# Attention masks from one selector, an earlier first pair of keys, moved weight roundings, and a single stationary for the routing logits

### What does this kernel compute?

```python
h = tok(x)                                   # 16 images: 36 patches, norm, 768->256, norm, class row, positions
h = concat([h, txt], axis=1)                 # 16 x 114 x 256
h = h + attn(layernorm(h))                   # 16 heads, causal softmax, latent keys and values
h = h + ffn(layernorm(h))

# ffn, for each token t
weights = routing(x @ Wr / temperature)      # 8 experts: in-zone weights, or the best two
hid = silu(x @ Wg[e]) * (x @ Wu[e])
out = sum_e weights[e] * (hid @ Wd[e])
```

### What was edited?

Five things are changed around the routing product. The four `later` products of each image's scores go; the selector of the triangles, now `unit_s`, has its last column repeated, and the last row of each strip of `causal` is masked throughout, so that the same sixteen products give the whole mask. The keys of the first two images are scaled by ScalarE (first image) and VectorE (second), with their own semaphore, and the last patch transposes stand behind them. One GpSimd weight split waits for two embedded tiles. The roundings of expert weights in the feed-forward stage move from experts 0, 2, 4 to 0, 3, 5 (high) and 1, 3, 5 (low). The first routing product waits for an earlier pair of keys. Last, `wrh` and `wrl` become columns 0 to 7 and 32 to 39 of one stationary `wrs`: two products replace each three, the copy takes 40 rows, and a product with `fold` (two ones in each column) brings the logits back in place of the transpose.

```diff
-        wrh = sb(ctx, "wrh", [128, KT, 128], F32R)
-        wrl = sb(ctx, "wrl", [128, KT, 128], F32R)
+        wrs = sb(ctx, "wrs", [128, KT, 128], F32R)
+        wrh, wrl = wrs[:, :, 0:NE], wrs[:, :, STRIP:STRIP + NE]
+        fold = sb(ctx, "fold", [STRIP + NE, NE])
...
+            pool.memset(unit_s[:, :], 0.0).then_inc(unit_set, 1)
+            pool.wait_ge(ident_ready, 3)
+            pool.affine_select(out=triangle[0][:, :].rearrange("p (a k) -> p a k", k=STRIP),
...
+                               compare_op=ALU.is_ge, fill=MASKED, base=STRIP - 2, pattern=[[STRIP, NB], [0, STRIP]],
...
             pool.wait_ge(attw3_hi, 3)
+            pool.wait_ge(z_ready, 2)
...
-                if n in (0, 2, 4):
+                if n in (1, 3, 5):
                     weights_low(5 + n // 2)
...
+                act.copy(unit_s[strip(i), 3 * STRIP:4 * STRIP - 1],
+                         ident[strip(i), STRIP * i:STRIP * (i + 1) - 1]).then_inc(unit_set, 1)
+                act.copy(unit_s[strip(i), 0:3 * STRIP],
+                         ident[strip(i), STRIP * (i + 1) - 1:STRIP * (i + 1)].to_broadcast([STRIP, 3 * STRIP])).then_inc(unit_set, 1)
...
                 if g == 0:
                     act.wait_ge(halves_set, 2)
+                    for a in range(2):
+                        act.activation(head_keys[0][:, a, 0, :], proj_b[:, 0:TG], ACT.Identity,
+                                       scale=halves[:, a:a + 1]).then_inc(first_keys, 1)
+                    return
...
-                act.copy(lgT[:, :], proj_b[0:NE, 0:TC]).then_inc(lgT_ready, 1)
+                act.copy(lgT[:, :], proj_b[0:STRIP + NE, 0:TC]).then_inc(lgT_ready, 1)
...
             high_latents(0)
+            keys_out(0)
             patches_out(5)
-            keys_out(0)
...
-                if n in (0, 2, 4):
+                if n in (0, 3, 5):
                     weights_high(5 + n // 2)
...
+            for a in range(2):
+                dve.tensor_scalar(head_keys[0][:, a, 1, :], trans[:, TG:2 * TG], halves[:, a:a + 1], None,
+                                  ALU.mult).then_inc(first_keys, 1)
...
+                    dve.tensor_tensor(fold[:, :], ident[0:STRIP + NE, 0:NE], ident[0:STRIP + NE, STRIP:STRIP + NE],
+                                      ALU.add).then_inc(wr_ready, 1)
...
-                for i in range(NB):
-                    pe.matmul(bank(i)[0:T, 0:TC], later[strip(i), :], keys[strip(i), :].unsqueeze(1).to_broadcast([STRIP, NB, T]),
-                              start=True, stop=False, skip_group_check=True)
-                triangles(causal)
+                triangles(unit_s, causal, True)
...
             def route(c):
-                pe.wait_ge(wr_ready, 1)
+                pe.wait_ge(wr_ready, 2)
...
-                    pe.wait_ge(keys_ready, 2 * (G - 2))
+                    pe.wait_ge(keys_ready, 2 * (G - 3))
...
-                    last = three_pass(pe, proj_b[:, 0:TC], wrh[:, k, :], wrl[:, k, :], x2_chunk(x2h, k, c), x2_chunk(x2l, k, c),
-                                      k == 0, k == KT - 1)
+                    pe.matmul(proj_b[:, 0:TC], wrs[:, k, :], x2_chunk(x2h, k, c), start=(k == 0), stop=False)
+                    last = pe.matmul(proj_b[:, 0:TC], wrs[:, k, :], x2_chunk(x2l, k, c), start=False, stop=(k == KT - 1))
...
-                    last = pe.transpose(routing_bank(0 if c == 0 else 1)[0:T, at:at + NE], lgT[:, m * T:(m + 1) * T],
-                                        ident[0:NE, 0:NE])
+                    last = pe.matmul(routing_bank(0 if c == 0 else 1)[0:T, at:at + NE], lgT[:, m * T:(m + 1) * T],
+                                     fold[:, :], start=True, stop=True)
...
             project_qk(0, 0)
             project_qk(0, 1)
+            patch_transposes(5)
```

More of the change, by code:

```diff
@@ L136, in build @@
         wr_raw = sb(ctx, "wr_raw", [128, KT, NE])
-        wrh = sb(ctx, "wrh", [128, KT, 128], F32R)
-        wrl = sb(ctx, "wrl", [128, KT, 128], F32R)
+        wrs = sb(ctx, "wrs", [128, KT, 128], F32R)
+        wrh, wrl = wrs[:, :, 0:NE], wrs[:, :, STRIP:STRIP + NE]
+        fold = sb(ctx, "fold", [STRIP + NE, NE])
         temp = sb(ctx, "temp", [128, 2])
         power = sb(ctx, "power", [128, 1])
-        lgT = sb(ctx, "lgT", [NE, TC])
+        lgT = sb(ctx, "lgT", [STRIP + NE, TC])
         rt = sb(ctx, "rt", [T, 10, NI * NE])
@@ L155, in build @@
         keys_raw = sb(early, "keys_raw", [T, 128])
-        later_raw = sb(early, "later_raw", [T, 128])
         triangle = [sb(early, f"triangle{d}", [128, 128], BF16) for d in range(2)]
@@ L184, in build @@
         unit = sb(upto_attention, "unit", [128, 7 * STRIP], BF16)
-        later = sb(upto_attention, "later", [128, T], F32R)
+        unit_s = sb(upto_attention, "unit_s", [128, 7 * STRIP], BF16)
         column = sb(upto_attention, "column", [128, 2 * PT + 6])
@@ L279, in build @@
         keys_ready = sem("keys_ready")
+        first_keys = sem("first_keys")
         queries_ready = sem("queries_ready")
@@ L548, in _ @@
             pool.memset(mv[:, :, :], 1.0).then_inc(mv_set, 1)
-            pool.memset(wrh[:, :, :].bitcast(F32), 0.0).then_inc(wr_cleared, 1)
-            pool.memset(wrl[:, :, :].bitcast(F32), 0.0).then_inc(wr_cleared, 1)
+            pool.memset(wrs[:, :, :].bitcast(F32), 0.0).then_inc(wr_cleared, 1)
             pool.memset(ident[:, :], 1.0).then_inc(ones_set, 1)
@@ L562, in _ @@
             pool.memset(unit[:, :], 0.0).then_inc(unit_set, 1)
+            pool.memset(unit_s[:, :], 0.0).then_inc(unit_set, 1)
+            pool.wait_ge(ident_ready, 3)
+            pool.affine_select(out=triangle[0][:, :].rearrange("p (a k) -> p a k", k=STRIP),
+                               in_=triangle[0][:, :].rearrange("p (a k) -> p a k", k=STRIP),
+                               compare_op=ALU.is_ge, fill=MASKED, base=STRIP - 2, pattern=[[STRIP, NB], [0, STRIP]],
+                               channel_multiplier=-1).then_inc(ident_ready, 1)
             blocks = Steps(pool, blocks_set)
-            blocks(pool.memset(keys_raw[:, :], 0.0))
-            blocks.then(pool.memset(later_raw[:, :], 0.0))
+            blocks.then(pool.memset(keys_raw[:, :], 0.0))
             blocks.then(pool.memset(by_strip(keys_raw[:, :])[:, :, 0:NB], 1.0))
@@ L570, in _ @@
                 blocks.then(pool.memset(by_strip(keys_raw[first:min(first + STRIP, T), :])[:, :, NB:at + NB], BLOCKED))
-                blocks.then(pool.memset(by_strip(later_raw[0:first, :])[:, :, at:at + 1], -1.0))
             scaling = Steps(pool, pool_step)
@@ L685, in embeddings_normalised @@
                 norm(zn[t % 2][0:w, :], z[0:w, t, :], rstd, offset, Z_COL[t]).then_inc(zn_ready, 1)
-            act.wait_ge(ident_ready, 3)
-            act.wait_ge(unit_set, 1)
+            act.wait_ge(ident_ready, 4)
+            act.wait_ge(unit_set, 2)
             for i in range(NB):
                 act.copy(unit[strip(i), 3 * STRIP:4 * STRIP], ident[strip(i), strip(i)]).then_inc(unit_set, 1)
+                act.copy(unit_s[strip(i), 3 * STRIP:4 * STRIP - 1],
+                         ident[strip(i), STRIP * i:STRIP * (i + 1) - 1]).then_inc(unit_set, 1)
+                act.copy(unit_s[strip(i), 0:3 * STRIP],
+                         ident[strip(i), STRIP * (i + 1) - 1:STRIP * (i + 1)].to_broadcast([STRIP, 3 * STRIP])).then_inc(unit_set, 1)
                 act.copy(causal[strip(i), :], triangle[0][strip(i), strip(i)]).then_inc(unit_set, 1)
@@ L702, in _ @@
             act.copy(keys[:, :], trans[:, 0:T]).then_inc(blocks_ready, 1)
-            act.copy(later[:, :], trans[:, T:2 * T]).then_inc(blocks_ready, 1)
             act.wait_ge(attw_in, 16)
@@ L817, in _ @@
             act.wait_ge(wr_in, 32)
-            act.wait_ge(wr_cleared, 2)
-            act.copy(wrh[:, :, 0:NE], wr_raw[:, :, :]).then_inc(wrh_ready, 1)
+            act.wait_ge(wr_cleared, 1)
+            act.copy(wrh, wr_raw[:, :, :]).then_inc(wrh_ready, 1)
             for n in range(1, NI):
@@ L1185, in _ @@
             queries_out(0)
+            dve.wait_ge(halves_set, 2)
+            dve.wait_ge(qk_ps, 2)
+            for a in range(2):
+                dve.tensor_scalar(head_keys[0][:, a, 1, :], trans[:, TG:2 * TG], halves[:, a:a + 1], None,
+                                  ALU.mult).then_inc(first_keys, 1)
             embedding_moments(3)
@@ L1268, in _ @@
                     embedding_moments(5)
-                    dve.wait_ge(wr_cleared, 2)
+                    dve.wait_ge(wr_cleared, 1)
                     dve.wait_ge(wrh_ready, 1)
-                    dve.tensor_tensor(wrl[:, :, 0:NE], wr_raw[:, :, :], wrh[:, :, 0:NE].bitcast(F32),
-                                      ALU.subtract).then_inc(wr_ready, 1)
+                    dve.tensor_tensor(wrl, wr_raw[:, :, :], wrh.bitcast(F32), ALU.subtract).then_inc(wr_ready, 1)
+                    dve.tensor_tensor(fold[:, :], ident[0:STRIP + NE, 0:NE], ident[0:STRIP + NE, STRIP:STRIP + NE],
+                                      ALU.add).then_inc(wr_ready, 1)
```

(30 more changed lines are left out.)

### Where does the old version spend its time?

One profiled execution on the slowest core, in us unless ns is written; L12 is line 12 of the kernel. 1 busy time (PEld: TensorE's weight loads), 2 busy tenths in 40 slices (PEclk: granted clock), 3 DMA queues, 4 the chain that ended last, 5 costly groups with the idle time before them and its releaser, 6 DMA issues.

```text
span 423.6 us, 9195 instructions
## 1 busy us (share of the span) xinstructions
PE 392.6 (93%) x3677; PEld 341.1 (81%) x3677; DVE 243.8 (58%) x534; ACT 185.7 (44%) x311; POOL 153.6 (36%) x220
## 2 busy tenths in 40 slices
PE   3988998999998779989999999999999999999993
PEld 2876777777787667979999899989999999999982
DVE  4788777777767783445873255663434434444352
ACT  5334436757756545458533364232323223222230
POOL 3272214465254313655632142333323333233330
PEclk9999999999999999989999999999999999999998
DMA  7740000020221122133002112012221101122001
GB/s 204 227 148 24 13 3 23 7 77 3 76 77 34 46 76 49 44 96 99 23 22 47 24 43 68 24 23 49 37 66 31 44 24 43 25 66 46 22 1 44
DMA packets 14210, 22.21 MB, mean 52 GB/s; under 512 B 1887, under 2 KB 12331, under 8 KB 14040
## 3 DMA queue, kind: packets, MB, share of 16 engines
q1 hardware_dynamic: 14168, 21.63, 18.7%
HBM read 19.09 MB, written 1.93 MB: 50 GB/s over the span
## 4 chain that ended last, share of the span: by engine, by line
PE 72%; DVE 10%; ACT 6%; issue 3%; POOL 3%; DMA 2%; SPq 1%; POOLq 0%; DVEq 0%; ACTq 0%
PE ring L89 12%; PE ring L90 11%; PE ring L91 11%; PE proj_a L89 4%; PE proj_a L90 4%; PE proj_a L91 4%; ACT probs L764 4%; PE trans L89 3%; PE trans L91 3%; PE trans L90 3%; PE ring L1555 3%; PE psY L1568 2%; DMA praw<-in_patches 2%; DVE mx L1075 2%; PE ring L1525 2%
## 5 line engine op out<-in xcount | busy, mean ns | idle before, releaser
L657 POOL TENSOR_TENSOR hf<-sg,wu 128x456 f32<-128x456 f32 x64 | 74.6, 1171 | 147.4 <-DVE wu L1297 107.2
L89 PE MATMUL ring<-x2h,expert_w_hi 128*128 128x456 f32 x252 | 93.1, 369 | 0.0
L90 PE MATMUL ring<-x2h,expert_w_lo 128*128 128x456 f32 x252 | 92.8, 368 | 0.0
L91 PE MATMUL ring<-x2l,expert_w_hi 128*128 128x456 f32 x252 | 92.3, 366 | 0.0
L1297 DVE TENSOR_TENSOR wu<-ring,wb 128x456 f32<-128x456 f32 x63 | 39.4, 631 | 83.8 <-PE ring L91 77.3
L880 ACT ACTIVATE sg<-ring 128x456 f32<-128x456 f32 x63 | 34.6, 551 | 108.6 <-PE ring L91 108.6
L1304 DVE TENSOR_TENSOR hl<-hf,hh 128x456 fp32r<-128x456 f32 x64 | 53.4, 839 | 28.1 <-ACT hh L887 26.0
L887 ACT CAST hh<-hf 128x456 fp32r<-128x456 f32 x64 | 36.2, 572 | 37.5 <-POOL hf L657 37.3
L89 PEld LDWEIGHTS ring<-x2h,expert_w_hi 128*128 128x128 f32 x252 | 47.3, 188 | 4.8
L91 PEld LDWEIGHTS ring<-x2l,expert_w_hi 128*128 128x128 f32 x252 | 47.3, 188 | 4.8
L90 PEld LDWEIGHTS ring<-x2h,expert_w_lo 128*128 128x128 f32 x252 | 47.3, 188 | 4.4
(11 more groups left out here) (255 smaller groups left out, 700.9 us busy)
## 6 DMA issues: line engine op xcount, KB each, us to landing
wb<-routing_rows SPq DMA_DIRECT2D x32, 228.0 KB, 3.1
stage<-in_expert_weights SPq DMA_DIRECT2D x8, 768.0 KB, 4.3
out_tokens<-res SPq DMA_DIRECT2D x8, 228.0 KB
praw<-in_patches SPq DMA_DIRECT2D x5, 324.0 KB
h<-in_txt SPq DMA_DIRECT2D x2, 616.0 KB
raw<-in_attn_weights SPq DMA_DIRECT2D x1, 1024.0 KB, 13.3
wproj<-in_W_proj SPq DMA_DIRECT2D x1, 768.0 KB, 6.8
h<-emb SPq DMA_DIRECT2D x16, 36.0 KB
```

The source lines that it names most:

```text
L89: pe.matmul(out, whi, xhi, start=first, stop=False)
L90: pe.matmul(out, wlo, xhi, start=False, stop=False)
L91: return pe.matmul(out, whi, xlo, start=False, stop=last)
L657: pool.tensor_tensor(hf[m][:, :], sg[m][:, :], wu[m][:, :], ALU.mult).then_inc(hf_ready, 1)
```

### How long did it take before?

| what | before |
| --- | --- |
| median of three runs | 426.18 us |
| profiled execution, its own time | 425.33 us |
| profiled execution, span | 423.6 us |
| TensorE busy | 392.6 us (93%) |
| VectorE, ScalarE, GpSimd busy | 243.8, 185.7, 153.6 us |
| TensorE share of the chain that ended last | 72% |
| VectorE, ScalarE, GpSimd share of that chain | 10%, 6%, 3% |
| mean granted TensorE clock | 0.993 |

### What was expected?

TensorE, busy 93% of the span, was taken as the bound. Gains of 4.3 + 1.7 - 0.3 + 3 + 1 = 9.7 us, counted as 9 after new VectorE waits, gave 417.2 us, between 413.5 and 421.5.

### Faster or slower?

The kernel needs nearly the same time, 0.43% less.

| | before | after |
| --- | --- | --- |
| median (8 runs each) | 426.01 us | 423.91 us (423.07 to 424.87) |
| ratio, 95% interval | | 0.9957 (0.9941 to 0.9972) |
| profiled execution, span | 423.6 us | 422.7 us |
| TensorE busy | 392.6 us | 389.6 us |
| VectorE busy, share of the chain | 243.8 us, 10% | 249.0 us, 14% |

What follows compares the result with a forecast made beforehand.

Steps and rivals of the forecast that it cites:

- the mask: Attention scores: without the four `later` products each image saves 0.27 us, about 4.3 us for sixteen, nearly all on the path.
- the roundings: Feed-forward start: low split moved behind the second expert's `hf` ends a 1.7 us wait and slow clock; 3 us counted.
- the new routing product: Routing: one of three passes dropped, eight products of 0.21 us, 1.7 us won, less 0.3 us for `fold`.
- the keys on VectorE: First scores' 1.4 us wait for keys: work halved between two engines and placed earlier, about 1 us won.
- new waits on VectorE: Allowance for the whole kernel: 0.7 us off the summed gain of 9.7 us, leaving 9 us.
- three of the four terms: The summed gains: scores 4.3 us, routing 1.7 - 0.3 us, expert-weight split 3 us, first keys 1 us.
- the product with `fold`: Routing, bringing the logits back in place of the transpose: may cost 0.3 us in all.
- The small copies on ScalarE: Front, while the patches still come in: more such copies set against the keys' gain of about 1 us, no size given.

### Why was the prediction wrong?

The forecast was 417.2 us, 9 us faster; it is 423.9, 2.1 us faster. The direction was right, and so was where the new mask and the moved roundings win. The main cause of the small gain: the mask wins 2.3 us and not 4.3, the roundings 1.6 and not 3, and the new routing product and the keys on VectorE, which were to win 1.4 and 1, win nothing: by the traces they lose about 1.2 and 0.8 us in their own stages, and by the medians 1.0 together. The prediction took 0.7 us off for new waits on VectorE. Such waits are what failed in three of the four terms, and they took far more.

**The mask: 4.3 us predicted, 2.3 measured.** The prediction took 0.27 us from each of 16 images, "nearly all on the path, since the exponential and the maxima hang on the end of the scores". With the mask alone put into the kernel before, attention shrank by 2.29 us: nine of 15 distances between exponentials gave 0.20 to 0.27 us. The other six gave nothing, and TensorE's wait for VectorE's maxima grew from 3.2 to 4.2 us. The step that failed is that all of it lay on the path. In four of those six VectorE, still at other work such as low parts and statistics of other tokens, started the maxima that TensorE waits for there 0.38 to 0.74 us after the end of the scores; in eight of the nine that shrank it was 0.13 to 0.15 us. In another of the six no scores are made, and one stays open. The scores of the first two images stand ahead of the first exponential, and there the first maxima did not move either (10.17 us behind the token transposes before, 10.18 with the mask alone). The chain of waits of the changed kernel shows one of these places:

```profile
99.81 0.63 DVE xl L1074
100.44 0.34 DVE stats L1110
100.78 0.29 DVE mv L1010 x4
...
101.37 2.07 DVE mx L1089
...
103.58 0.47 PE ring L1569 x4
```

TensorE's scores had ended at about 100.7 us; from then to 101.37 VectorE's own queue set the start of the maxima, and the transposed scores waited for them.

**The routing: 1.4 us won predicted, 1.2 us lost measured.** Two products less for a chunk do win 2 x 0.21 = 0.41 us. But the prediction put the product with `fold` at 0.3 us more in all, and it is 0.57 us more for each chunk: it is an f32 product, recorded as two matmuls, and at 8 columns each of its eight matmuls still takes about 0.11 us. That loses 0.16 us a chunk. This term, mis-sized, is the step that failed. With the routing alone put back the kernel took 423.00 us, 0.9 less (with the keys put back as well, 0.2 less than with the keys alone), and the time from expert 6 to the last expert fell from 188.15 to 186.96 us. Two of the four returns and one of the four routing products stand there, 2 x 0.57 - 0.41 = 0.73 us of the 1.19. The most of the rest lies in experts 14 to 22, which take 60.54 to 60.56 us in four kernels with the new routing and 60.00 in the kernel before and three with the old; why, no run shows.

**The roundings: 3 us predicted, 1.6 measured.** Two kernels that both have the new mask and the old keys and routing, and differ in the moved roundings and one wait of GpSimd, took 424.56 and 422.88 us. Up to expert 5 the term came out as predicted: the second of the two gained 3.3 us there. The stall of 1.7 us at the second expert is gone, and the twelve down products behind it take 2.58 us in the changed kernel; before, at a granted clock of 0.50 to 0.65 in the slices of 1 us, they took 4.12. At expert 6 it lost 1.7 us of this again, and 1.6 stay. The prediction's step that failed is that the freed time lasts: TensorE now waits at expert 6 for the second set of routing weights, which VectorE makes. One of GpSimd's moved splits runs beside the last part of that chain. Timelines of VectorE, GpSimd and TensorE in the changed kernel, and last of VectorE in the kernel before, the same three operations:

```profile
211.47 1.32 DVE L1172 TENSOR_TENSOR rt<-rt,rs 114x32 f32<-114x32 f32 x1
212.82 1.22 DVE L1173 SCALAR_TENSOR_TENSOR rt<-rt 114x32 f32<-114x32 f32 x1
214.07 1.20 DVE L1183 TENSOR_TENSOR rt<-rt 114x32 f32<-114x32 f32 x1
215.31 0.19 DVE L1184 TENSOR_TENSOR rt<-rt 114x32 f32<-114x32 f32 x1
```

```profile
211.46 3.77 POOL L632 TENSOR_TENSOR expert_w_lo<-stage,expert_w_hi 128x512 fp32r<-128x512 f32 x3 [2.06 <-ACT expert_w_hi L782]
```

```profile
217.97 0.27 PE L1649 MATMUL psY<-ident,rt 114*32 114x114 f32 x1 [0.74 <-DVE rt L1179]
218.61 0.44 PE L91 MATMUL ring<-x2h,expert_w_hi 128*128 128x456 f32 x1 [0.37 <-DVE wu L1317]
```

```profile
215.60 0.19 DVE L1158 TENSOR_TENSOR rt<-rt,rs 114x32 f32<-114x32 f32 x1
215.82 0.19 DVE L1159 SCALAR_TENSOR_TENSOR rt<-rt 114x32 f32<-114x32 f32 x1
216.05 0.19 DVE L1169 TENSOR_TENSOR rt<-rt 114x32 f32<-114x32 f32 x1
```

Three small operations take 1.2 to 1.3 us while the three splits run, and the next takes 0.19 when they are done. That is 3.2 us more on a chain that then runs without a break into TensorE's wait. The Trainium skill, SBUF — State Buffer, section Who interferes with whom, says that a VectorE instruction with two inputs in SBUF contends with a GpSimd instruction that reads SBUF, and that the port pair they share is an exclusive lock. The trace agrees: each slow operation lasts about as long as one split (3.77 / 3 = 1.26 us). Before, the chain met one group of splits too, at 205.90 us, where three of its operations took 1.0 to 1.3 us, but not in its last part. The moved splits meet it twice, at 195.20 and at 211.46 us.

With the roundings alone put back the median was 425.91 us, 2.0 above the changed kernel's, but in the profiled execution the way to expert 6 was only 0.2 us longer, since no slow clock followed the stall this time. In the three of its ten executions with a mean granted clock of 0.995 or 0.996 it took 422.98 to 424.09 us, no more than the changed kernel. Likewise the kernel with the mask alone took 422.61 and 422.75 us in the two of twelve executions with a clock of 0.997, and 423.77 to 425.83 in the ten with 0.992 to 0.994. So as far as these go, the move is worth little in an execution whose clock does not fall. What decides whether it falls, no run shows.

**The first keys: 1 us won predicted, about 0.8 us lost at the first maxima.** Scores started sooner, as predicted, but 0.4 us and not 1: TensorE then waits 0.65 us for the copy of the last patches, whose transposes had been moved to between the key products and the scores. What failed is the step from there to the end: the next reader of the scores is VectorE, and the scaling had been given to it. Its own queue set the start of the first maxima already: with the mask alone the scores ended 0.25 us sooner and the maxima did not move. Its first row maxima came 10.96 us after the token transposes and not 10.17, in all kernels with these keys 10.81 to 10.96, in all without 10.17 or 10.18. With the keys alone put back the kernel took 423.10 us. Attention gives part of the loss back: with the keys put back it took 110.15 us and not 109.43, and with keys and routing put back 109.60 and not 109.34 with the routing alone. With both put back the kernel took 422.88 us, 0.1 less than with the routing alone, so the net loss by the keys lies between 0.1 and 0.8 us and is not settled.

**The small copies on ScalarE** were rightly taken as minor: with them moved behind the scaling of the projection weights the kernel took 424.13 us.

The token transposes came 0.3 to 1.7 us later in every other kernel than in the one profile of the kernel before, at 33.45 us also with the mask alone. Part of that is the length of the slow stretch at the start, where matmuls are 0.43 us apart and not 0.22: two kernels that differ only behind this stretch began it at 9.48 and 9.49 us and left it so that the next group began at 14.51 and at 13.31. The granted clock of the rows reads 1.00 there, so what slows them isn't shown. The Trainium skill, TensorE: Matmul & The Clock Gate, section What's actually happening, says that the number of slow products at a kernel's start differs between runs of one kernel. The trace agrees as far as one run each of these two kernels can show it. So single profiles can't be compared in the front to better than about 1 us, and a part of the 1.4 us by which the changed kernel's profile is later stays open.

### What carries over to other kernels?

A product taken off the busiest engine is worth its time only where that engine's own work ends last: count the repetitions in which another engine's result is waited for, and leave them out. Before work is given to a second engine to shorten one wait, see what that engine does next on the same path. A tiny product in place of a transpose is priced from a row of such a product: here four of 8 columns took 0.89 us, and the four transposes 0.31.

### What did the runs show of the hardware?

The slow level of TensorE's clock, granted 0.50, came behind a stall of 1.7 us in two kernels (at 184 and 185 us, after the wait for `hl`) but not behind a stall of 1.4 us at the same place in a third, which instead had it at 48 and at 157 us. With it the twelve down products behind the stall took 4.12 and 4.11 us, without it 2.56: 1.6 us for one stretch. An f32 product of 40 rows and 8 columns costs about 0.22 us on TensorE (0.89 us for four), as much as one of the two removed products of 456 columns, which had cost 0.41 us together.
